# LSTM input projection moved from its own stage into the LSTM loop, one gate column of 50 later steps per turn

### What is the reference?

```python
x = x + gnn(layernorm(x)) + mix(layernorm(x))
x = x + ffn(layernorm(x))

def ffn(x, W_ih, W_hh, b_ih, b_hh, ...):
    x_proj = jnp.einsum('btd,gd->btg', x, W_ih) + b_ih + b_hh
    def step(carry, xp):
        h, c = carry
        gates = xp + h @ W_hh.T
        i, f, g, o = jnp.split(gates, 4, axis=-1)
        c = jax.nn.sigmoid(f) * c + jax.nn.sigmoid(i) * jnp.tanh(g)
        h = jax.nn.sigmoid(o) * jnp.tanh(c)
        return ((h, c), h)
    _, hs = jax.lax.scan(step, (h0, c0), jnp.swapaxes(x_proj, 0, 1))
    ...
```

### What was edited?

`xp_tab` is gone. The stage ahead of the LSTM only normalises and transposes, with four buffers in place of two, and keeps all transposed rows in SBUF, in the place that later takes the LSTM's outputs (`hist`). The gate projections live in `xp`, two halves of 50 steps (`PT`) by 10 columns (`PG`), of which the last two are computed twice and not read. The first 50 steps are projected ahead of the loop. In each turn TensorE computes one gate column for 50 later steps with two matmuls (`project`, in place of `fill`); its weights are brought to a fixed place by DMA each turn, its input rows once in ten turns. VectorE adds the bias and writes the column after its last hidden state of the turn. The feeding DMAs read `xp` in SBUF.

```diff
-                    with pe.Fori(0, NT // 2):
-                        for b in range(2):
...
-                            for c in range(GT):
-                                for k in range(KC):
-                                    m = pe.matmul(p_x[2 * b + c // 4][:, (c % 4) * R:(c % 4 + 1) * R], wi[:, k, c, :], zt[:, b, k, :],
-                                                  start=(k == 0), stop=(k == KC - 1))
-                            m.then_inc(t_px, 1)
+                    for t in range(NT):
+                        pe.wait_ge(n_z, t + 1)
+                        for k in range(KC):
+                            m = pe.transpose(p_z[t % 4][:, k * R:(k + 1) * R], z[:, t % 4, k * 128:(k + 1) * 128], idn[0:R, 0:R])
+                        m.then_inc(n_pt, 1)
...
+                    for t in range(NT):
+                        act.wait_ge(n_pt, t + 1)
+                        act.activation(hist[:, :, t * R:(t + 1) * R], p_z[t % 4][:, 0:KC * R].rearrange("p (k r) -> p k r", k=KC),
+                                       ACT.Copy).then_inc(n_zt, 1)
...
-                    def feed(h, tile, it):
+                    def feed(h, par, t0):
                         sp.wait_ge(l_xf[h], 1)
                         sp.sem_inc(l_xf[h], -1)
-                        sp.dma_start(xq[h][:].rearrange("p t c -> p (t c)"), rows(h, tile, it)).then_inc(l_x[h], 16)
+                        sp.dma_start(xq[h][:], xp[:, par, ds(t0 + HB[0] * h, HB[h]), 0:GT]).then_inc(l_x[h], 16)
+
+                    def piece(g, t0=None):
+                        sp.wait_ge(l_pf, 1)
+                        sp.sem_inc(l_pf, -1)
+                        if t0 is None:
+                            for k in range(KC):
+                                sp.dma_start(wc[:, k * 128:(k + 1) * 128], wi[:, ds(g, 1), k * 128:(k + 1) * 128].rearrange("p a c -> p (a c)")).then_inc(l_w, 16)
+                        else:
+                            sp.dma_start(wc[:], wi[:, g, :]).then_inc(l_w, 16)
+                            sp.dma_start(zc[:], hist[:, :, ds(t0, PT)]).then_inc(l_w, 16)
...
-                    def fill(h):
-                        for q in range(4):
-                            pe.matmul(p_g[h][3][32 * q:32 * q + 32, 384:480], wh[:, 0, 32 * q:32 * q + 32], wh[:, 0, 0:96],
-                                      start=False, stop=True, skip_group_check=True)
+                    def project():
+                        pe.wait_ge(l_w, 32)
+                        pe.sem_inc(l_w, -32)
+                        for k in range(KC):
+                            m = pe.matmul(p_g[0][3][:, 384:384 + PT], wc[:, k * 128:(k + 1) * 128], zc[:, k, :],
+                                          start=False, stop=(k == KC - 1), skip_group_check=True)
+                        m.then_inc(l_pd, 1)
...
                             for k in range(KC):
+                                if s == 0 and k == 1:
+                                    pe.wait_ge(l_ev, 1)
+                                    pe.sem_inc(l_ev, -1)
                                 gate(6 + k, 0)
                                 gate(6 + k, 1).then_inc(l_g[2 + k], 1)
...
-                                fill(1 - h)
+                                project()
...
-                    with dve.Fori(0, IT):
+                    def turn_of(par, g):
                         for s in range(TS):
...
+                        dve.wait_ge(l_pd, 1)
+                        dve.sem_inc(l_pd, -1)
+                        dve.tensor_scalar(xp[:, par, :, ds(g, 1)].rearrange("p t c -> p (t c)"), p_g[0][3][:, 384:384 + PT], gbias[:, ds(g, 1)], None,
+                                          ALU.add).then_inc(l_ev, 1)
+                        dve.drain().then_inc(l_pf, 1)
                         for q in l_s + [l_o0, l_tc1]:
                             dve.sem_inc(q, -TS)
+
+                    with dve.Fori(0, NP // 2):
+                        for par in range(2):
+                            with dve.Fori(0, PG) as g:
+                                turn_of(1 - par, g)
+                    with dve.Fori(0, PG) as g:
+                        turn_of(1, g)
```

More of the change, by code:

```diff
@@ L55 @@
 TS = sum(HB)
+PT = 50
+NP = N // PT
+PG = PT // TS
 G4 = 4 * D
@@ L95, in gps_kernel @@
     q_tab = nc.dram_tensor("q_tab", (NS, 128, KC * SR), F32).ap()
-    xp_tab = nc.dram_tensor("xp_tab", (NT, 128, R * GT), F32).ap()
     edge_pj = edge_tab.rearrange("(p j) c -> p j c", j=EC)
@@ L126, in gps_kernel @@
         x1, merged = x1_all[0:R, :, 0:D], x1_all[0:R]
+        held = sb(top, "held", [128, max(NT * D, KC * (HB[1] + N))])
+        y = held[0:R, 0:NT * D].rearrange("p (a c) -> p a c", c=D)
+        hist_ = held[:, 0:KC * (HB[1] + N)].rearrange("p (k n) -> p k n", k=KC)
+        hist = hist_[:, :, HB[1]:]
+        wi, gbias = sb(top, "wi", [128, PG, KC * 128]), sb(top, "gbias", [128, PG])
+        xp = sb(top, "xp", [128, 2, PT, PG])
         scn = sb(top, "scn", [R, NT, 2])
@@ L170, in gps_kernel @@
         with ExitStack() as mid:
-            y = sb(mid, "y", [R, NT, D])
             with ExitStack() as ctx:
@@ L1152, in gps_kernel @@
                 junk = sb(ctx, "junk_t", [R, 2, D])
-                z = sb(ctx, "z_t", [R, 2, D])
-                zt = sb(ctx, "zt_t", [128, 2, KC, R])
-                wi_, wi = sb(ctx, "wi_", [128, KC, G4]), sb(ctx, "wi", [128, KC, GT, 128])
+                z = sb(ctx, "z_t", [R, 4, D])
+                wi_ = sb(ctx, "wi_", [128, KC, G4])
                 gb, gb2, gsc = (sb(ctx, n, [128, GT]) for n in ("gb_", "gb2", "gsc"))
-                xo = sb(ctx, "xo", [128, 2, R, GT])
                 p_x = [ps(ctx, f"p_x{b}") for b in range(4)]
@@ L1160, in gps_kernel @@
                 p_t = [ps(ctx, f"p_tt{b}") for b in range(2)]
-                t_in, t_go, t_tail, t_pm = sem("t_in"), sem("t_go"), sem("t_tail"), sem("t_pm")
+                t_in, t_wi, t_tail, t_pm = sem("t_in"), sem("t_wi"), sem("t_tail"), sem("t_pm")
                 t_er = [sem(f"t_er{g}") for g in range(NG)]
@@ L1165, in gps_kernel @@
                 t_un, t_th = sem("t_un"), sem("t_th")
-                t_px, t_xo = sem("t_px"), sem("t_xo")
-                t_st = [sem("t_st0"), sem("t_st1")]
+                t_px = sem("t_px")
+                p_z = [p_t[0], p_t[1], p_x[2], p_x[3]]
+                PARAMS = 9
                 t_x, t_xf = [sem("t_x0"), sem("t_x1")], sem("t_xf")
@@ L1180, in _ @@
                             sp.dma_start(to, frm).then_inc(t_in, 16)
+                    assert len(loads) == PARAMS
                     for n, (tab, width) in enumerate([(x, D)] * 10 + [(node_tab, D)] * 10):
@@ L1186, in _ @@
                             sp.dma_start(rows_in[rows, n % 2], tab[r0:r0 + 5 * R, 0:width].rearrange("(j p) c -> p j c", p=R)[rows]).then_inc(t_x[n % 2], 16)
-                    sp.wait_ge(t_in, 16 * len(loads))
-                    sp.nop().then_inc(t_go, 1)
-                    with sp.Fori(0, NT // 2) as i:
-                        for b in range(2):
[L1191 to L1194, removed]
                 @block.gpsimd
@@ L1221, in _ @@
                     pe.wait_ge(t_u, NT)
-                    with pe.Fori(0, NT // 2):
-                        for b in range(2):
-                            pe.wait_ge(n_z, 1)
-                            pe.sem_inc(n_z, -1)
-                            for k in range(KC):
[L1227 to L1230, removed]
-                            for c in range(GT):
-                                for k in range(KC):
-                                    m = pe.matmul(p_x[2 * b + c // 4][:, (c % 4) * R:(c % 4 + 1) * R], wi[:, k, c, :], zt[:, b, k, :],
-                                                  start=(k == 0), stop=(k == KC - 1))
-                            m.then_inc(t_px, 1)
+                    for t in range(NT):
[3 more added lines that the diff above has]
+                        m.then_inc(n_pt, 1)
+                    pe.wait_ge(t_wi, 1)
+                    pe.wait_ge(n_zt, 1)
+                    for c in range(GT):
+                        for k in range(KC):
+                            m = pe.matmul(p_x[0][:, c * PT:(c + 1) * PT], wi[:, c, k * 128:(k + 1) * 128], hist[:, k, 0:PT],
+                                          start=(k == 0), stop=(k == KC - 1))
+                    m.then_inc(t_px, 1)
                 @block.scalar
@@ L1309, in with_x @@
                         dve.tensor_tensor(y[:, 5 * n:5 * n + 5, :], y[:, 5 * n:5 * n + 5, :], rows_in[:, n % 2], ALU.add).then_inc(t_xf, 1)
+                    dve.memset(xp[:], 0.0)
+                    then(dve.memset(gsc[:], 0.5))
+                    then(dve.memset(gsc[:, 2:6:3], 1.0))
+                    dve.wait_ge(t_in, 16 * PARAMS)
+                    then(dve.tensor_tensor(gb[:], gb[:], gb2[:], ALU.add))
+                    for k in range(KC):
+                        v_ = wi_[:, k, :].rearrange("p (q c r) -> p c q r", q=4, c=GT)
+                        for n in range(PG):
```

(49 more changed lines are left out.)

### Where does the old version spend its time?

The page is one execution under the profiler, slowest core; times in us unless marked ns, Lnnn a source line. Parts: engine busy times, 40 slices in busy tenths (PEclk is TensorE's granted clock), DMA queues, the critical chain, the costliest instruction groups (busy, mean ns, idle before and its releaser), DMA issues. The chain is left out here.

```text
span 14047.0 us, 1966202 instructions
## 1 busy us (share of the span) xinstructions
PE 12484.1 (89%) x904408; PEld 11138.5 (79%) x904408; DVE 6593.4 (47%) x47099; ACT 6859.4 (49%) x42397; POOL 2897.1 (21%) x4502
## 2 busy tenths in 40 slices
PE   3898979785899999999999999999999999999998
PEld 2686868674788888888888888888888888888886
DVE  5868686865333333333333333333333333333335
ACT  2676767661344444444444444444444444444443
POOL 5777777771000000000000000000000000000000
PEclk7999999997999999999999999999999999999998
DMA  4666666663000000000000000000000000000000
GB/s 102 180 166 179 167 179 166 175 160 99 26 3 2 3 2 3 2 3 2 3 2 3 2 3 2 3 2 3 2 2 2 2 2 2 2 2 2 2 2 20
DMA packets 706153, 593.31 MB, mean 42 GB/s; under 512 B 545624, under 2 KB 621946, under 8 KB 693757
## 3 DMA queue, kind: packets, MB, share of 16 engines
q1 hardware_dynamic: 470224, 343.62, 9.5%
q0 software_dynamic: 221600, 223.50, 6.8%
q10 hardware_dynamic: 14182, 24.55, 0.6%
HBM read 311.62 MB, written 277.74 MB: 42 GB/s over the span
## 5 line engine op out<-in xcount | busy, mean ns | idle before, releaser
L1546 PE MATMUL p_g<-ring,wh 128*32 128x16 f32 x800000 | 8105.7, 185 | 657.5 <-DVE ring L1649 403.8
L1546 PEld LDWEIGHTS p_g<-ring,wh 128*32 128x32 f32 x800000 | 7493.9, 109 | 1433.1 <-DVE ring L1649 1130.6
L1587 ACT ACTIVATE cell<-p_g 128x3 f32<-128x3 f32 x12500 | 2173.6, 174 | 5601.0 <-PE p_g L1546 5601.0
L1642 DVE CUSTOM_DVE_ANT_1 cj<-cell 128x4 f32<-128x4 f32 x12500 | 2036.1, 163 | 5731.7 <-ACT cell L1587 5731.7
L1684 POOL COPY hist<-ring 128x6 f32 x2501 | 471.5, 189 | 10241.9 <-POOLq L1683 10241.9
L429 POOL DMA_INDIRECT eb<-node_tab,eidx x1650 | 2169.4, 1315 | 619.5 <-issue 456.2
L1520 PE MATMUL p_g<-xq,idn 128*32 128x24 f32 (+3 forms) x80032 | 1615.3, 189 | 62.2 <-PEq L1533 16.3
L1520 PEld LDWEIGHTS p_g<-xq,idn 128*32 128x32 f32 x80032 | 1254.8, 110 | 233.8 <-issue 16.5
L1649 DVE SCALAR_TENSOR_TENSOR ring<-og,p_g 128x1 f32<-128x1 f32 x6250 | 970.7, 155 | 634.6 <-ACT p_g L1591 1.8
L1591 ACT ACTIVATE tc<-cell 128x1 f32<-128x1 f32 x6250 | 1215.9, 195 | 0.0
L1591 ACT ACTIVATE p_g<-cell 128x1 f32<-128x1 f32 x6250 | 1088.3, 174 | 0.0
(11 more groups left out here) (235 smaller groups left out, 7509.7 us busy)
## 6 DMA issues: line engine op xcount, KB each, us to landing
edge_tab<-eb SPq DMA_DIRECT2D x96, 1133.1 KB
edge_tab<-eb SPq DMA_DIRECT2D x96, 793.2 KB
eb<-node_tab,eidx POOLq DMA_INDIRECT x1650
q_tab<-x SPq DMA_DIRECT2D x100, 250.0 KB, 4.0
xp_tab<-xo SPq DMA_DIRECT2D x50, 500.0 KB, 2.6
xq<-xp_tab SPq DMA_DIRECT2D x1251, 8.0 KB, 1.7
xq<-xp_tab SPq DMA_DIRECT2D x1250, 12.0 KB, 1.7
edge_tab<-eb SPq DMA_DIRECT2D x96, 131.5 KB
```

The lines of the kernel that those rows point to most:

```text
L1546: m = pe.matmul(to[32 * q:32 * q + 32], wh[:, k, D * q + 32 * c:D * q + 32 * c + 32], ring[:, (s - 1) % TS, k:k + 1].broadcast_to([128, w] ...
L1587: act.activation(cell[:, s, k, 0:6:2], gate_at(h, u, k)[:, :, 0], ACT.Tanh).then_inc(l_s[k], 1)
L1642: dve.tensor_tensor_reduce(cj[:, k, :].rearrange("p (a b) -> p a b", a=2), cell[:, s, k, 0:4].rearrange("p (a b) -> p a b", a=2), cell[:, ...
```

### How long did it take before?

| | before |
|---|---|
| median time | 14062.99 us |
| span of the profiled execution | 14047.0 us |
| TensorE matmul busy | 12484.1 us (89%) |
| VectorE busy | 6593.4 us (47%) |
| ScalarE busy | 6859.4 us (49%) |
| granted TensorE clock in the LSTM loop, 5000 to 6000 us | 1.00 |
| granted TensorE clock in the projection stage, 3400 to 3550 us | 1.00 |
| matmuls of the recurrence (L1546) | 800000 records, 8105.7 us busy |
| matmuls of the input projection (L1233) | 1600 records, 192.6 us busy |

### What did the forecast say?

Prediction: TensorE bounds the projection stage, one serial chain of 1.65 us per step the LSTM loop. From 14063 us, minus 213 for the stage, plus 100 for the loop (0.08 us per turn), gives 13950 us, range 13850 to 14090.

### What happened to the run time?

New time over old: 1.0736, so slower.

The changed kernel takes 15099.08 us (median of 4 runs, 15090.19 to 15116.73) where the kernel before took 14064.85 us beside it: ratio 1.0736, 95% interval 1.0721 to 1.0752. It is slower, by 1034 us.

The account below looks back on a forecast made before the run.

Parts of the forecast that it names:

- the full-width matmuls: Seam between step five and next turn: two matmuls, 4 passes, need 0.46 us on TensorE, up to 0.1 us late.
- The projection stage: Ahead of the LSTM: 239 us, bound by TensorE, shrinks to 23 us plus 3 us, giving back about 213 us.
- 50 tiles: Projection stage ahead of the LSTM: a tile put at 0.45 us with four buffers, so 23 us.
- the first block: Preparation ahead of the LSTM loop: put at 3 us, beside 23 us for the tiles.
- VectorE would fit the new work: Turn seam: eviction, drain and semaphore updates take 0.5 to 0.75 us of VectorE's 0.72 us, 8006.57 to 8007.29.
- The drain: VectorE at the turn seam: counted with eviction and semaphore updates in one sum of 0.5 to 0.75 us.
- The weight loads: In each loop turn: two loads by DMA land more than a microsecond ahead of need.
- The strongest way to the other side: Turn seam: VectorE overruns its gap, with TensorE's lateness costs 0.25 us a turn, 312 us, ending at 14160; slower 0.14.

### Why was the prediction wrong?

The main cause of the slowdown is what the change put at the end of VectorE's turn: a wait for the projection's matmuls, the eviction (the bias addition that moves the new column from PSUM to SBUF), a drain that holds the instruction stream until the eviction is done, and behind them the semaphore updates and the branch, on a chain where the next step needs VectorE at once. The first step of a turn went from 1.65 to 2.31 us in the mean of all turns, 0.66 of the 1.00 us that a turn lost. Taking the wait, the eviction and the drain out made the changed kernel 608 us faster (15099 to 14491 us). In kernels whose loop DMAs read HBM, taking out this work and the full-width matmuls together moved the time from 14864 to 13875 us, 989 us.

The second cause is the new DMAs: their sources lie in SBUF, and TensorE pauses after they are issued. They make the second and third step 0.20 us longer in the changed kernel; reading from HBM instead, with nothing else edited, gave 235 us there and 514 us in the kernel without eviction and with the filler matmuls back (14389 to 13875 us). The third is the full-width matmuls, 0.15 us in the fifth step.

The steps of the forecast, which came to 13950 us where 15099 was measured:

- The projection stage, 239 us, would shrink to 26 us, a gain of 213 us. Right, though its two parts missed in opposite directions: 50 tiles took 18 us in place of 23 and the first block 4.6 us in place of 3, so the stage takes 22.6 us, and the loop begins 205 us earlier.
- VectorE would fit the new work, put at 0.5 to 0.75 us, into the 0.72 us between the last hidden state and the next cell state. This step failed: the stretch became 1.58 us (8001.02 to 8002.60). The forecast took the idle time of an engine for free time of its instruction stream. In the kernel before the four semaphore updates run from 8006.4 to 8006.7 us and the branch stands at 8006.9 us, 0.3 to 0.4 us before the next operation at 8007.29; the stream of the kernel after needs about that time too from its branch. So there was next to no slack: even without the eviction, with the filler matmuls back and the DMAs reading HBM, what was left of the change, the nested loop and two waits, made the first step 1.68 us long in the mean. Nearly all that was added came on top. Four updates of 21 ns each take 0.3 us from the first to the last, since between two recorded durations lies time that the busy sums don't have. The Trainium skill ("Perfetto Trace Analysis", § Sequencer-only Instruction (DRAIN, etc)) says that the profiler reports only the execution of such an instruction, and that its wait and the passing on of its semaphore are hidden; the trace agrees, with starts about 0.1 us apart for 21 ns each.
- The drain was counted as part of that sum, not as what orders it. With the drain alone taken out the first step fell from 2.31 to 1.90 us, since the semaphore updates then run beside the eviction. The whole kernel gained only 224 us: in that kernel the weight loads are issued 0.6 to 0.7 us later in the turn, and the second to fourth step came out 0.23 us longer together.
- The full-width matmuls would need 0.46 us and come up to 0.1 us late. Right in kind, too small in size: their four passes stand in the trace with 0.65 us, and the fifth step takes 1.80 us in place of 1.65. Putting the filler back in a kernel without eviction gave 103 us, since a part of those 0.15 us came back as a longer second step. How much of the 0.66 us of the first step is VectorE's wait for these matmuls no run separates.
- The weight loads would land long before they are needed, and so cost nothing. They did land in time, but the forecast had no term for what these DMAs and the feeds (the DMAs that bring five steps' projections), now both reading SBUF, do to TensorE. With the filler back and no eviction, a turn is 0.41 us longer when the loop's DMAs read SBUF than with the same pieces read from HBM (8.701 and 8.286 us). The Trainium skill ("SBUF — State Buffer", its opening and § Terms) says that the engines' ports and the DMAs' ports are separate and can't contend; taken as the whole story, that would leave the source without effect, and here the measurement of 514 us decides. What in the chip makes the pause these runs don't show: it lies ahead of the DMAs' packets, so it need not be the ports.
- The strongest way to the other side was named rightly, an overrun of VectorE's gap together with TensorE's lateness, but priced at 0.25 us a turn where these two cost 0.81 us, and the DMAs another 0.20 us. Taken out one after the other the parts look different: 0.48 us with the eviction, 0.09 us with the full-width matmuls, 0.41 us with the SBUF sources (9.265, 8.788, 8.701, 8.286 us per turn, 8.263 before), because without VectorE's added work a pause of TensorE stands in the first step as well. The 0.02 us that is left is in the first step, about half of it from one turn in twenty, where the outer of the two nested loops turns over (1.93 us).

Part of the loss lay in how the change was made, not in its idea: a TensorE matmul behind the wait for the eviction can release the DMA queue as well as a drain. That alone gave 14876 us, still 5.8% slower than before. A version with the eviction at another step, or with DMAs from HBM that carry the right data, wasn't tried.

### What carries over to other kernels?

Before work is put into an engine's gap in a serial loop, read what its queue already does there: semaphore updates, register operations and the branch stand in no busy sum, and here they filled nearly the whole of a gap of 0.72 us. An instruction stream that waits and drains ahead of its bookkeeping puts all the bookkeeping on the chain. Let it run beside the work (without the drain the first step was 0.41 us shorter); doing it first is an idea that no run here tried. And 1250 turns make 0.1 us into 125 us: the 205 us of preparation saved once were worth 0.16 us per turn.

### What did the runs show of the hardware?

DMAs with their source in SBUF made TensorE pause for 0.12 to 0.15 us each, 0.8 to 1.0 us after their issue, while it worked from SBUF: 8.701 us per turn against 8.286 us with the same number of packets (972 and 976 per turn) to the same places read from HBM. From HBM none of the 6250 steps shows a pause between its two sets of gates. The total is shown for DMAs of 8 to 128 KB in pieces of 32 to 1024 bytes, four per turn; length and place of a single pause are read from a few turns. In the turn looked at it lies ahead of the DMA's packets: TensorE fell behind by 8011.3 us, and the DMA engines' share was 0.00 until 8011.50.

On VectorE, four semaphore updates of 21 ns took 0.3 us from the first to the last, and from the loop's branch to the next operation lay 0.3 to 0.4 us. A drain took 333 ns beside an eviction of 308 ns.

In the turns looked at ScalarE's gates (0.17 to 0.18 us) and VectorE's last hidden state (0.15 to 0.16 us) kept their durations in all kernels.
